# Spreading the links of an operand split over slots, and reading a counting row from PSUM in a relational graph convolution

## The chip, the cores and the metric

One core of a Trainium2 chip runs the whole program. The metric is the device time of one execution in microseconds.

## The reference

Two relational graph convolutions over 2500 nodes with 256 features, 80000 edges and 8 relations, then a residual and a layer norm:

```python
def _rgcn_layer(x, W, self_w, b, src, dst, edge_type, num_nodes):
    xW = jnp.einsum('ni,rio->rno', x, W)
    msg = xW[edge_type, src]
    agg = jax.ops.segment_sum(msg, dst, num_segments=num_nodes)
    return agg + x @ self_w + b
h = jax.nn.relu(_rgcn_layer(x, W1, self_w1, b1, src, dst, edge_type, N_NODES))
out = _rgcn_layer(h, W2, self_w2, b2, src, dst, edge_type, N_NODES)
return _layernorm(x + out, axis=-1)
```

The edges are sorted by `dst`, and low destinations have more of them than high ones.

## The kernel before

The 80000 edges are 625 tiles of 128. For each tile of the cold part, GpSimd gathers the 128 source rows from HBM (`gather`), VectorE makes a one-hot matrix of their (node, relation) keys (`make_onehots`), TensorE multiplies the two (`multiply_group`), and VectorE adds the product into `sums`; ten row buffers form a ring. The hot tiles (the first 160 in layer 1, 180 in layer 2) are done without a gather: for each, VectorE makes two comparison matrices, `spot` and the 960-wide `step`, TensorE multiplies them into count matrices (`build`), and these multiply the node table, which is held as three 16-bit parts (`dense`). The table gets its three parts in ten pieces (`split`, `spread_part`): ScalarE rounds a piece to bf16, TensorE copies it to PSUM through an identity, VectorE subtracts, ScalarE rounds the rest, TensorE copies, VectorE subtracts again. Both kinds of work share the first 245 (225) slots of a layer, one gathered tile a slot; each engine's program is a fixed order by slot. In layer 1 the pieces begin at slot 7, in layer 2 at slot 1, two slots to a piece. After the shared slots a loop does the remaining tiles and the dense transform of each block of 125 nodes.

Of the kernel before, what the change touches and what calls it, by code (L numbers as in the profile page):

```python
# [5 lines left out]
F32 = mybir.dt.float32  # L6
# [11 lines left out]
def gnn_resnorm(nc, x, src, dst, edge_type, w1, self_w1, b1, w2, self_w2, b2, out):  # L18
# [94 lines left out]
    def at_slots(layer, slots, shift):  # L113
# [4 lines left out]
                for layer in range(2)]  # L118

    LAND = 2  # L120
    SPLIT = [(P, k, min(k + LAND, KT - 1)) for k in range(0, KT - 1, LAND)] + [(KREST, KT - 1, KT)]
    SPLIT_FROM = [6, 0]

    split_at = [[[(c, j) for c in range(len(SPLIT)) for j in range(2) if SPLIT_FROM[layer] + 2 * c + 1 + j == slot]
                 for slot in range(MIXED[layer])] for layer in range(2)]
    hot_adds_at = [[[p for p in range(QUADS[layer]) if unit_slot[layer][(p + 1) * UNITS - 1] == slot]
                    for slot in range(MIXED[layer])] for layer in range(2)]
    quad_loads_at = [[[p for p in range(QUADS[layer]) if unit_slot[layer][(p + 1) * UNITS - 1] - 3 == slot]
                      for slot in range(MIXED[layer])] for layer in range(2)]
    steps_at = [[[b for b in range(MOST) if late[b] == layer and max(build_slot[b] - 2, TABLES_AT) == slot]  # L130
                 for slot in range(MIXED[layer])] for layer in range(2)]

    spots = []
    for p in range(QUADS[1]):
# [6 lines left out]
    with ExitStack() as ctx:  # L141
# [93 lines left out]
            bank = banks[PRODUCTS[phase][i % len(PRODUCTS[phase])]]  # L235
            return bank[:, 0:HALVES * COLS].rearrange("p (h c) -> p h c", h=HALVES)

        ps_iota = banks[2][:, 0:P]
        ps_part = banks[3][:, 0:LAND * D].rearrange("p (k d) -> p k d", d=D)
        ps_dense = banks[3][:, 0:HALVES * QUAD * CW].rearrange("p (h g c) -> p h g c", h=HALVES, g=QUAD)  # L240
        ps_out = banks[4][0:NODES, 0:D]
# [200 lines left out]
        def _(pool):  # L442
# [24 lines left out]
            for layer, table in enumerate((x, hidden)):  # L467
                if layer:
                    pool.wait_ge(transformed, F0 + NT)
                    pool.iota(count_to, [[1, STEPS]], base=0, channel_multiplier=0,  # L470
                              allow_small_or_imprecise_dtypes=True).then_inc(s_iota, 1)
                    pool.wait_ge(hidden_out, 16 * (F0 + NT))
                for i in range(MIXED[layer]):
                    if i % RING == 0:
                        pool.wait_ge(staged, STAGED[layer] + i // RING + 1)
                    pool.wait_ge(multiplied, M0 + BASE[layer] + i - RING + 1)
                    gather(table, i % RING, src_now[:, i // RING % 2, i % RING:i % RING + 1]).then_inc(landed[i % RING], 16)
                if layer == 0:
                    pool.wait_ge(s_width, 1)
                    passes = pool.value_load(scalars_row[0:1, WIDTH:WIDTH + 1], min_val=0, max_val=N * R) // COLS  # L480
                with pool.If(passes > 0):
                    pool.wait_ge(multiplied, M0 + BASE[layer] + MIXED[layer])
                    with pool.Fori(0, passes):
                        with pool.Fori(0, TILES):
                            pool.wait_ge(x_staged, 1)
                            pool.sem_clear(x_staged)
                            gather(table, 0, src_gen[:, 0:1]).then_inc(x_landed, 16)
                        pool.wait_ge(x_pass, 1)
                        pool.sem_clear(x_pass)
                        pool.dma_reset(range(x_landed.num, x_landed.num + 1))  # L490
                        pool.sem_clear(x_landed)
                        pool.nop().then_inc(x_reset, 1)

                    pool.wait_ge(x_over, layer + 1)
                with pool.Fori(0, LOOPS[layer]) as c:
                    for j in range(BODY):
                        i = MIXED[layer] + j
                        if i % RING == 0 or j == 0:
                            pool.reg_mov(need, BODY // RING * c + (STAGED[layer] + i // RING + 1))
                            pool.wait_ge(s_width, 1)  # L500
                            pool.wait_ge(staged, need)

                        pool.reg_mov(need, BODY * c + (M0 + BASE[layer] + i - RING + 1))  # L503
                        pool.wait_ge(s_width, 1)
                        pool.wait_ge(multiplied, need)
                        gather(table, i % RING, src_now[:, i // RING % 2, i % RING:i % RING + 1]).then_inc(landed[i % RING], 16)
# [14 lines left out]
        def _(pe):  # L521
# [123 lines left out]
            def spread_part(layer, c, j):  # L645
                many, a, z = SPLIT[c]
                pe.wait_ge([part_high, part_middle][j], PIECES_X * layer + c + 1)
                if j:
                    pe.wait_ge(rest_left, PIECES_X * layer + c + 1)
                elif c:  # L650
                    pe.wait_ge(parted, PIECES_X * layer + c)
                else:
                    pe.wait_ge(s_ident16, 1)
                pe.matmul(ps_part[0:many, 0:z - a, :], ident16[0:many, 0:many], parts_x[j][0:many, a:z, :],  # L654
                          start=True, stop=True).then_inc(spread_out, 1)
# [23 lines left out]
            for layer in range(2):  # L679
                for i in range(MIXED[layer]):  # L680
                    if i in closes[layer]:
                        multiply_group(layer, closes[layer][i])
                    if layer == 0 and i == 6:
                        turn_last()
                    if layer == 0 and i == 8:
                        turn_widest()
                    for b in builds_at[layer][i]:
                        build(b)
                    for u in units_at[layer][i]:
                        dense(layer, u)  # L690
                    for c, j in split_at[layer][i]:
                        spread_part(layer, c, j)
                pe.wait_ge(hot_added, QUAD * (layer * QUADS[0] + QUADS[layer]))
                pe.wait_ge(added, A0 + BASE[layer] + MIXED[layer])
# [59 lines left out]
        def _(act):  # L754
# [112 lines left out]
            def hot_work(layer):  # L867
                first, stop = layer * HOT[0], HOT[layer]
                for slot in range(MIXED[layer]):
                    for n in range(len(windows)):  # L870
                        if late[ends[n] - 1] == layer and build_slot[ends[n] - 1] + 1 == slot:
                            for i in range(CHUNKS):
                                evacuate(n, i)
                    for c, j in split_at[layer][slot]:
                        if j == 0:
                            split(layer, c, 0)
                            split(layer, c, 1)

            def clear_over(layer):
                act.wait_ge(parted, PIECES_X * (layer + 1))  # L880
# [73 lines left out]
        def _(dve):  # L954
# [34 lines left out]
            dve.wait_ge(s_limits, 2)  # L989
            dve.tensor_scalar(offset_f, least, float(R), ceiling, ALU.mult, ALU.min).then_inc(s_offset, 1)  # L990
            dve.wait_ge(s_iota, 1)
            dve.tensor_copy(ps_iota, count_first[:, 0:P]).then_inc(s_iota_ps, 1)
            dve.wait_ge(s_typ, 16)
            dve.scalar_tensor_tensor(out=key_f, in0=dst_list, scalar=float(R), in1=typ_list,
                                     op0=ALU.mult, op1=ALU.add).then_inc(s_key_f, 1)
# [71 lines left out]

            def make_onehots(buf, o):
                return dve.tensor_tensor(onehot[:, o:o + BATCH, :],  # L1069
                                         ps_iota[:, None, 0:COLS].broadcast_to((P, BATCH, COLS)),  # L1070
                                         key_now[:, buf, o:o + BATCH][:, :, None].broadcast_to((P, BATCH, COLS)),
                                         ALU.is_equal)

# [12 lines left out]
            def spot_tiles(k):  # L1086
                b, many = spots[k]
                if k >= 2:
# [1 line left out]
                t = tile_of[b]  # L1090
                marks = late_spot[:, t - HOT[0]:t - HOT[0] + many] if late[b] else hot_spot[:, t:t + many]
                dve.tensor_tensor(spot[:, k % 2 * SPOTS:k % 2 * SPOTS + many, :],  # L1092
                                  ps_iota[:, None, 0:P].broadcast_to((P, many, P)),
                                  marks[:, :, None].broadcast_to((P, many, P)),
                                  ALU.is_equal).then_inc(spotted, many)

            def step_tile(b):
                if b >= TR:
                    dve.wait_ge(built, b - TR + 1)
                if b == HOT[0]:  # L1100
                    dve.wait_ge(s_iota, 2)
                t = tile_of[b]
                at_step = late_step[:, t - HOT[0]:t - HOT[0] + 1] if late[b] else hot_step[:, t:t + 1]
                dve.tensor_scalar(step[b % TR], count_to, at_step, None, ALU.is_equal).then_inc(stepped, 1)  # L1104

            def split(layer, c, j):
                many, a, z = SPLIT[c]
                rest = landing[c % LANDINGS][0:many, 0:z - a, :]
                dve.wait_ge(spread_out, 2 * (PIECES_X * layer + c) + j + 1)
                dve.tensor_tensor([rest, parts_x[2][0:many, a:z, :]][j], rest, ps_part[0:many, 0:z - a, :],  # L1110
                                  ALU.subtract).then_inc([rest_left, parted][j], 1)

# [26 lines left out]
            for layer in range(2):  # L1139
# [12 lines left out]
                if layer:  # L1152
                    dve.wait_ge(transformed, F0 + NT)
                hot_adds = layer * QUAD * QUADS[0]
                for i in range(MIXED[layer]):
                    if i % BATCH == 0 and i + BATCH < MIXED[layer]:
                        ahead = i + BATCH
                        if ahead % RING == 0:
# [26 lines left out]
                            load_group_offsets(layer, g + LOAD)  # L1185
                    for b in steps_at[layer][i]:
                        step_tile(b)
                    for c, j in split_at[layer][i]:
                        split(layer, c, j)
                    for p in quad_loads_at[layer][i]:  # L1190
                        load_quad_offsets(layer, p)
                    for p in hot_adds_at[layer][i]:
                        add_quad(layer, p, A0 + T0 + closed[layer][i])
                        hot_adds += QUAD
                    if i % RING == RING - 1:
                        buf = i // RING % 2
                        dve.wait_ge(multiplied, M0 + T0 + i + 1)
                        stage(src_col, src_now, layer, i // RING + 2, buf).then_inc(staged, 1)
                        stage(key_col, key_now, layer, i // RING + 2, buf).then_inc(keyed, 1)
                if layer == 0:  # L1200
                    dve.wait_ge(s_width, 1)
                    passes = dve.value_load(scalars_row[0:1, WIDTH:WIDTH + 1], min_val=0, max_val=N * R) // COLS
# [3 lines left out]
                def general(p, first, stop, back):  # L1206
                    with dve.Fori(first, stop) as t:
# [1 line left out]
                        dve.tensor_copy(key_gen[:, 0:1], key_col[:, bass.ds(t, 1)]).then_inc(x_dve, 1)  # L1209
                        dve.wait_ge(x_dve, 1)  # L1210
                        dve.sem_clear(x_dve)
                        dve.tensor_scalar(onehot[:, 0, :], ps_iota[:, 0:COLS], shift[:, 0:1], key_gen[:, 0:1],
                                          ALU.add, ALU.is_equal).then_inc(x_hot, 1)
                        base = dve.value_load(offset_row[0:1, bass.ds(t, 1)], min_val=0, max_val=N * R)

# [78 lines left out]
```

## Time and profile before

| | before |
|---|---|
| median time | 1254.67 us (1254.44 to 1255.6, three runs) |
| profiled execution | 1253.97 us |
| its span in the trace | 1252.1 us |
| TensorE matmul busy | 1129.7 us (90%) |
| VectorE busy | 529.8 us (42%) |
| ScalarE busy | 340.2 us (27%) |
| GpSimd busy | 892.8 us (71%) |

The busy shares are means over stages: the shared slots of layer 1 lie at about 25 to 325 us, those of layer 2 at about 650 to 950 us. A GpSimd `DMA_INDIRECT` is the making of one gather's descriptors. PE is TensorE, DVE VectorE, ACT ScalarE, POOL GpSimd. L654 is the copy through the identity, L1110 the subtraction, L852 the rounding, L627 and L614 the products of gathered tiles, L1104 the 960-wide comparison.

### The profile page before, as it was taken

The page shows a single profiled execution, that of the slowest core. Times are in us where ns is not written, and L with a number is a line of the kernel's source. Part 1 is how long each engine was busy: PE and PEld are TensorE (multiplying, and loading weights), DVE is VectorE, ACT ScalarE, POOL GpSimd, SP SyncE. Part 2 cuts the span into 40 slices and gives each one's busy share as a digit, 9 for nine tenths or more (in the row PEclk, how much of TensorE's full clock was granted, in tenths as well). Part 3 has the DMA queues.
Part 4 walks back from the last instruction along what each step waited for, and adds up shares of the span by engine and source line. Part 5 has one row for each costly group of instructions (what it writes and reads, how often), then busy time and mean ns, then how long its engine had stood idle before and what let it go on. Part 6 is the DMA issues. An engine that isn't in the chain of part 4 may idle for free. (4 is left out here: it accounts for less than half of the span.)

```text
span 1252.1 us, 27538 instructions
## 1 busy us (share of the span) xinstructions
PE 1129.7 (90%) x8426; PEld 1016.4 (81%) x8427; DVE 529.8 (42%) x1488; ACT 340.2 (27%) x436; POOL 892.8 (71%) x936
## 2 busy tenths in 40 slices
PE   3778899998989999999976799999898999999998
PEld 3457788888979999988864689889898999998787
DVE  7965555445433333344325423233233333433432
ACT  4221111111355454322203500000014443432323
POOL 7557777777777777777735577777777777776775
PEclk9999999999979999998987999999997999999898
DMA  4354444444434444434424554555533444443444
GB/s 122 115 173 134 128 131 140 146 145 146 137 110 126 117 121 124 121 117 120 116 89 121 155 162 145 168 169 168 147 105 109 125 123 120 128 120 117 115 119 133
DMA packets 78437, 163.59 MB, mean 131 GB/s; under 512 B 16519, under 2 KB 48869, under 8 KB 78364
## 3 DMA queue, kind: packets, MB, share of 16 engines
q0 software_dynamic: 43680, 119.33, 33.1%
q1 hardware_dynamic: 34684, 43.27, 10.8%
q8 instruction: 47, 0.77, 0.3%
q14 instruction: 26, 0.21, 0.1%
HBM read 147.59 MB, written 14.95 MB: 130 GB/s over the span
## 5 line engine op out<-in xcount | busy, mean ns | idle before, releaser
L463 POOL DMA_INDIRECT rows<-in_x_dram,src_now x465 | 450.7, 969 | 172.8 <-issue 110.8
L463 POOL DMA_INDIRECT rows<-hidden,src_now x445 | 424.6, 954 | 158.1 <-issue 103.3
L1076 DVE TENSOR_TENSOR sums<-sums,bank 128x192 f32 x678 | 238.9, 352 | 537.5 <-PE bank L614 222.4
L598 PE MATMUL bank<-weights,packed 128*125 128x256 f32 x1216 | 302.7, 387 | 0.2
L627 PE MATMUL bank<-onehot,rows 128*128 128x96 f32 x1880 | 264.0, 289 | 19.3 <-DMA rows<-hidden,src_now 9.2
L674 PE MATMUL bank<-sums 128*128 128x192 f16 x2760 | 270.0, 248 | 9.9 <-DVE sums L1137 9.9
L614 PEld LDWEIGHTS bank<-onehot,rows 128*128 128x128 f32 x1760 | 241.9, 200 | 37.8 <-issue 19.7
L674 PEld LDWEIGHTS bank<-sums 128*128 128x128 bf16 x2760 | 238.4, 100 | 35.5 <-issue 12.1
L627 PEld LDWEIGHTS bank<-onehot,rows 128*128 128x128 f32 x1880 | 245.8, 205 | 24.6 <-issue 20.5
L614 PE MATMUL bank<-onehot,rows 128*128 128x96 f32 x1760 | 245.0, 283 | 19.0 <-DVE onehot L1069 6.5
L598 PEld LDWEIGHTS bank<-weights,packed 128*125 128x125 f32 x1216 | 216.8, 191 | 25.1 <-issue 0.6
L785 ACT ACTIVATE packed<-sums 128x1000 f32 (+1 forms) x76 | 153.5, 2023 | 200.7 <-DVE sums L1076 150.9
L1069 DVE TENSOR_TENSOR onehot<-bank,key_now 128x480 f32<-128x480 f32 x184 | 120.1, 653 | 61.4 <-PE bank L614 28.4
L641 PE MATMUL bank<-sums 128*128 128x480 bf16 x360 | 104.4, 383 | 24.4 <-DVE sums L1092 14.9
L863 ACT ACTIVATE sums<-bank 128x480 f16<-128x480 f32 x104 | 53.3, 565 | 208.4 <-PE bank L641 208.3
L805 ACT ACTIVATE sums<-cells 128x1920 f32<-128x1920 f32 (+3 forms) x12 | 35.4, 3002 | 239.2 <-PE bank L674 239.2
L1104 DVE TENSOR_SCALAR sums<-sums 128x960 bf16<-128x960 f16 x160 | 74.0, 488 | 8.3 <-issue 6.1
L641 PEld LDWEIGHTS bank<-sums 128*128 128x128 bf16 x360 | 34.8, 106 | 37.9 <-DVE sums L1092 21.9
L852 ACT ACTIVATE sums<-sums 128x512 bf16<-128x512 f32 (+2 forms) x44 | 25.1, 588 | 84.2 <-DVE sums L1110 78.7
L654 PE MATMUL bank<-sums,ident 128*128 128x512 bf16 (+2 forms) x44 | 17.8, 406 | 33.1 <-ACT sums L852 26.9
L654 PEld LDWEIGHTS bank<-sums,ident 128*128 128x128 bf16 (+1 forms) x44 | 4.4, 101 | 49.4 <-ACT sums L852 41.0
L573 PE MATMUL bank<-weights,own_t 128*125 128x256 f32 x160 | 41.2, 380 | 1.1 <-ACT own_t L797 1.1
(102 smaller groups left out, 395.8 us busy)
## 6 DMA issues: line engine op xcount, KB each, us to landing
quad_dram<-sums SPq DMA_DIRECT2D x40, 240.0 KB, 2.4
sums<-quad_dram SPq DMA_DIRECT2D x10, 960.0 KB, 5.3
rows<-in_x_dram,src_now POOLq DMA_INDIRECT x465
rows<-hidden,src_now POOLq DMA_INDIRECT x445
weights<-in_L_gnn_W_dram SPq DMA_DIRECT2D x16, 256.0 KB
own<-in_x_dram SPq DMA_DIRECT2D x20, 125.0 KB
hidden<-result SPq DMA_DIRECT2D x20, 125.0 KB
own<-hidden SPq DMA_DIRECT2D x20, 125.0 KB
```

The costliest lines, as they stand in the source:

```text
L463: return pool.indirect_dma_start(out=rows[:, buf, :], out_offset=None, in_=table, in_offset=bass.IndirectOffsetOnAxis(ap=index, axis=0))
L573: pe.matmul(ps_out[:, :], own_t[:, h, :], weights[:, R, h, :], start=start and h == 0, stop=False)
L598: mm = pe.matmul(ps_out[:, :], packed[:, h, r, :], weights[:, r, h, :], start=(h, r) == parts[0], stop=False)
L614: mm = pe.matmul(to[:, h, :], rows[:, buf, h * P:(h + 1) * P], onehot[:, buf, :], start=True, stop=True)
L627: mm = pe.matmul(to[:, h, :], rows[:, i % RING, h * P:(h + 1) * P], onehot[:, i % RING, :], start=i == first, stop=i == stop - 1)
L641: mm = pe.matmul(build_bank[n % 2 * CHUNKS + i][:, 0:CC], spot[:, spot_of[b], :], step[b % TR][:, i * CC:(i + 1) * CC], start=opens, stop= ...
L674: mm = pe.matmul(ps_dense[:, h, :, :], parts_x[part][0:K, k, h * P:(h + 1) * P], quads[p % NQ][0:K, :, k, :], start=k == 0 and part == 0, ...
L785: act.activation(packed[:, h, :, :], sums[:, h, bass.ds(n * NC, NC)].rearrange("p (m r) -> p r m", r=R), ACT.Copy).then_inc(packed_ready, 1)
L863: act.activation(quads[p % NQ][:, g, i * KC:(i + 1) * KC, :], build_bank[n % 2 * CHUNKS + i][:, 0:CC].rearrange("p (k c) -> p k c", k=KC), ...
L1069: return dve.tensor_tensor(onehot[:, o:o + BATCH, :], ps_iota[:, None, 0:COLS].broadcast_to((P, BATCH, COLS)), key_now[:, buf, o:o + BATCH ...
L1076: return dve.tensor_tensor(part, part, to, ALU.add)
L1104: dve.tensor_scalar(step[b % TR], count_to, at_step, None, ALU.is_equal).then_inc(stepped, 1)
```

## The change

The copies of a piece, which stood in neighbouring slots, now stand three slots apart and those of different pieces alternate; ScalarE's rounding is issued one slot before the copy that reads it, VectorE's subtraction at the start of the slot after it. One PSUM bank still serves all copies, so each copy waits for the subtraction before it in the new order. The staging of the next ten indices moves from the end of a slot to the start of the next, behind that subtraction. The counting row 0 to 959, in fp16, is copied whole to PSUM once. All comparisons against it that read PSUM now read it as fp16 instead of fp32; the 960-wide ones read it from there from the 117th tile on (44 in layer 1, 20 in layer 2), and from SBUF before that. The iota that refilled the SBUF row ahead of layer 2 is gone.

```diff
--- before.py
+++ after.py
@@ -119,16 +119,25 @@
 
     LAND = 2
     SPLIT = [(P, k, min(k + LAND, KT - 1)) for k in range(0, KT - 1, LAND)] + [(KREST, KT - 1, KT)]
-    SPLIT_FROM = [6, 0]
-
-    split_at = [[[(c, j) for c in range(len(SPLIT)) for j in range(2) if SPLIT_FROM[layer] + 2 * c + 1 + j == slot]
-                 for slot in range(MIXED[layer])] for layer in range(2)]
+    SPLIT_FROM = [6, 1]
+
+
+    SPREADS = [sorted((SPLIT_FROM[layer] + 2 * c + 3 * j, c, j) for c in range(len(SPLIT)) for j in range(2))
+               for layer in range(2)]
+    spread_before = {(c, j): SPREADS[0][n - 1][1:] if n else None for n, (_, c, j) in enumerate(SPREADS[0])}
+    spread_number = {(c, j): n + 1 for n, (_, c, j) in enumerate(SPREADS[0])}
+
+    def parts_at(layer, slot):
+        return [(c, j) for s, c, j in SPREADS[layer] if s == slot]
+
     hot_adds_at = [[[p for p in range(QUADS[layer]) if unit_slot[layer][(p + 1) * UNITS - 1] == slot]
                     for slot in range(MIXED[layer])] for layer in range(2)]
     quad_loads_at = [[[p for p in range(QUADS[layer]) if unit_slot[layer][(p + 1) * UNITS - 1] - 3 == slot]
                       for slot in range(MIXED[layer])] for layer in range(2)]
     steps_at = [[[b for b in range(MOST) if late[b] == layer and max(build_slot[b] - 2, TABLES_AT) == slot]
                  for slot in range(MIXED[layer])] for layer in range(2)]
+
+    IN_SBUF = ends[QUAD * (QUADS[0] // 2) - 1]
 
     spots = []
     for p in range(QUADS[1]):
@@ -235,7 +244,7 @@
             bank = banks[PRODUCTS[phase][i % len(PRODUCTS[phase])]]
             return bank[:, 0:HALVES * COLS].rearrange("p (h c) -> p h c", h=HALVES)
 
-        ps_iota = banks[2][:, 0:P]
+        ps_count = banks[2].bitcast(F16)[:, 0:STEPS]
         ps_part = banks[3][:, 0:LAND * D].rearrange("p (k d) -> p k d", d=D)
         ps_dense = banks[3][:, 0:HALVES * QUAD * CW].rearrange("p (h g c) -> p h g c", h=HALVES, g=QUAD)
         ps_out = banks[4][0:NODES, 0:D]
@@ -467,8 +476,6 @@
             for layer, table in enumerate((x, hidden)):
                 if layer:
                     pool.wait_ge(transformed, F0 + NT)
-                    pool.iota(count_to, [[1, STEPS]], base=0, channel_multiplier=0,
-                              allow_small_or_imprecise_dtypes=True).then_inc(s_iota, 1)
                     pool.wait_ge(hidden_out, 16 * (F0 + NT))
                 for i in range(MIXED[layer]):
                     if i % RING == 0:
@@ -645,10 +652,11 @@
             def spread_part(layer, c, j):
                 many, a, z = SPLIT[c]
                 pe.wait_ge([part_high, part_middle][j], PIECES_X * layer + c + 1)
-                if j:
-                    pe.wait_ge(rest_left, PIECES_X * layer + c + 1)
-                elif c:
-                    pe.wait_ge(parted, PIECES_X * layer + c)
+                if spread_before[c, j]:
+                    left, taken = spread_before[c, j]
+                    pe.wait_ge([rest_left, parted][taken], PIECES_X * layer + left + 1)
+                elif layer:
+                    pe.wait_ge(parted, PIECES_X * layer)
                 else:
                     pe.wait_ge(s_ident16, 1)
                 pe.matmul(ps_part[0:many, 0:z - a, :], ident16[0:many, 0:many], parts_x[j][0:many, a:z, :],
@@ -688,7 +696,7 @@
                         build(b)
                     for u in units_at[layer][i]:
                         dense(layer, u)
-                    for c, j in split_at[layer][i]:
+                    for c, j in parts_at(layer, i):
                         spread_part(layer, c, j)
                 pe.wait_ge(hot_added, QUAD * (layer * QUADS[0] + QUADS[layer]))
                 pe.wait_ge(added, A0 + BASE[layer] + MIXED[layer])
@@ -871,10 +879,8 @@
                         if late[ends[n] - 1] == layer and build_slot[ends[n] - 1] + 1 == slot:
                             for i in range(CHUNKS):
                                 evacuate(n, i)
-                    for c, j in split_at[layer][slot]:
-                        if j == 0:
-                            split(layer, c, 0)
-                            split(layer, c, 1)
+                    for c, j in parts_at(layer, slot + 1):
+                        split(layer, c, j)
 
             def clear_over(layer):
                 act.wait_ge(parted, PIECES_X * (layer + 1))
@@ -989,7 +995,7 @@
             dve.wait_ge(s_limits, 2)
             dve.tensor_scalar(offset_f, least, float(R), ceiling, ALU.mult, ALU.min).then_inc(s_offset, 1)
             dve.wait_ge(s_iota, 1)
-            dve.tensor_copy(ps_iota, count_first[:, 0:P]).then_inc(s_iota_ps, 1)
+            dve.tensor_copy(ps_count.bitcast(F32), count_first.bitcast(F32)).then_inc(s_iota_ps, 1)
             dve.wait_ge(s_typ, 16)
             dve.scalar_tensor_tensor(out=key_f, in0=dst_list, scalar=float(R), in1=typ_list,
                                      op0=ALU.mult, op1=ALU.add).then_inc(s_key_f, 1)
@@ -1067,7 +1073,7 @@
 
             def make_onehots(buf, o):
                 return dve.tensor_tensor(onehot[:, o:o + BATCH, :],
-                                         ps_iota[:, None, 0:COLS].broadcast_to((P, BATCH, COLS)),
+                                         ps_count[:, None, 0:COLS].broadcast_to((P, BATCH, COLS)),
                                          key_now[:, buf, o:o + BATCH][:, :, None].broadcast_to((P, BATCH, COLS)),
                                          ALU.is_equal)
 
@@ -1090,23 +1096,21 @@
                 t = tile_of[b]
                 marks = late_spot[:, t - HOT[0]:t - HOT[0] + many] if late[b] else hot_spot[:, t:t + many]
                 dve.tensor_tensor(spot[:, k % 2 * SPOTS:k % 2 * SPOTS + many, :],
-                                  ps_iota[:, None, 0:P].broadcast_to((P, many, P)),
+                                  ps_count[:, None, 0:P].broadcast_to((P, many, P)),
                                   marks[:, :, None].broadcast_to((P, many, P)),
                                   ALU.is_equal).then_inc(spotted, many)
 
             def step_tile(b):
                 if b >= TR:
                     dve.wait_ge(built, b - TR + 1)
-                if b == HOT[0]:
-                    dve.wait_ge(s_iota, 2)
                 t = tile_of[b]
                 at_step = late_step[:, t - HOT[0]:t - HOT[0] + 1] if late[b] else hot_step[:, t:t + 1]
-                dve.tensor_scalar(step[b % TR], count_to, at_step, None, ALU.is_equal).then_inc(stepped, 1)
+                dve.tensor_scalar(step[b % TR], count_to if b < IN_SBUF else ps_count, at_step, None, ALU.is_equal).then_inc(stepped, 1)
 
             def split(layer, c, j):
                 many, a, z = SPLIT[c]
                 rest = landing[c % LANDINGS][0:many, 0:z - a, :]
-                dve.wait_ge(spread_out, 2 * (PIECES_X * layer + c) + j + 1)
+                dve.wait_ge(spread_out, 2 * PIECES_X * layer + spread_number[c, j])
                 dve.tensor_tensor([rest, parts_x[2][0:many, a:z, :]][j], rest, ps_part[0:many, 0:z - a, :],
                                   ALU.subtract).then_inc([rest_left, parted][j], 1)
 
@@ -1152,7 +1156,15 @@
                 if layer:
                     dve.wait_ge(transformed, F0 + NT)
                 hot_adds = layer * QUAD * QUADS[0]
+                assert MIXED[layer] % RING
                 for i in range(MIXED[layer]):
+                    for c, j in parts_at(layer, i - 1):
+                        split(layer, c, j)
+                    if i and i % RING == 0:
+                        buf = (i - 1) // RING % 2
+                        dve.wait_ge(multiplied, M0 + T0 + i)
+                        stage(src_col, src_now, layer, i // RING + 1, buf).then_inc(staged, 1)
+                        stage(key_col, key_now, layer, i // RING + 1, buf).then_inc(keyed, 1)
                     if i % BATCH == 0 and i + BATCH < MIXED[layer]:
                         ahead = i + BATCH
                         if ahead % RING == 0:
@@ -1185,18 +1197,11 @@
                             load_group_offsets(layer, g + LOAD)
                     for b in steps_at[layer][i]:
                         step_tile(b)
-                    for c, j in split_at[layer][i]:
-                        split(layer, c, j)
                     for p in quad_loads_at[layer][i]:
                         load_quad_offsets(layer, p)
                     for p in hot_adds_at[layer][i]:
                         add_quad(layer, p, A0 + T0 + closed[layer][i])
                         hot_adds += QUAD
-                    if i % RING == RING - 1:
-                        buf = i // RING % 2
-                        dve.wait_ge(multiplied, M0 + T0 + i + 1)
-                        stage(src_col, src_now, layer, i // RING + 2, buf).then_inc(staged, 1)
-                        stage(key_col, key_now, layer, i // RING + 2, buf).then_inc(keyed, 1)
                 if layer == 0:
                     dve.wait_ge(s_width, 1)
                     passes = dve.value_load(scalars_row[0:1, WIDTH:WIDTH + 1], min_val=0, max_val=N * R) // COLS
@@ -1209,7 +1214,7 @@
                         dve.tensor_copy(key_gen[:, 0:1], key_col[:, bass.ds(t, 1)]).then_inc(x_dve, 1)
                         dve.wait_ge(x_dve, 1)
                         dve.sem_clear(x_dve)
-                        dve.tensor_scalar(onehot[:, 0, :], ps_iota[:, 0:COLS], shift[:, 0:1], key_gen[:, 0:1],
+                        dve.tensor_scalar(onehot[:, 0, :], ps_count[:, 0:COLS], shift[:, 0:1], key_gen[:, 0:1],
                                           ALU.add, ALU.is_equal).then_inc(x_hot, 1)
                         base = dve.value_load(offset_row[0:1, bass.ds(t, 1)], min_val=0, max_val=N * R)
 
```

## Rows read from the trace of the kernel before

**Rows 1.** Waits, 660 to 715 us: engine, what waited for; total us, times, longest
```profile
POOL rows L463 <- PE bank L627: 19.4, 9, 4.5
...
PE bank L654 <- ACT sums L852: 9.3, 10, 1.3
...
PE bank L654 <- DVE sums L1110: 4.1, 3, 1.8
```

**Rows 2.** Stretches: us, busy of PE, PEld, DVE, ACT, POOL (instructions), PEclk, DMA, GB/s
```profile
40.00:60.00 20.00, 13.90 (x83) 8.50 (x82) 18.52 (x43) 6.67 (x12) 10.47 (x11) 1.00 0.46 136
...
250.00:300.00 50.00, 46.56 (x440) 42.37 (x438) 23.21 (x65) 8.93 (x18) 38.11 (x40) 0.97 0.50 148
...
680.00:700.00 20.00, 12.58 (x63) 7.25 (x63) 13.63 (x28) 10.30 (x22) 8.92 (x10) 0.91 0.55 170
```

**Rows 3.** Instruction groups by shape on VectorE
```profile
L1104 DVE TENSOR_SCALAR sums<-sums 128x960 bf16<-128x960 f16 x160 | 74.0, 488 | 8.3 <-issue 6.1 <-PE bank L641 2.1
...
L1110 DVE TENSOR_TENSOR sums<-sums,bank 128x512 bf16<-128x512 f32 x18 | 12.3, 681 | 5.5 <-PE bank L654 5.5
...
L1104 DVE TENSOR_SCALAR sums<-sums,late_step 128x960 bf16<-128x960 f16 x20 | 10.1, 514 | 0.8 <-issue 0.8
```

## Prediction

> In the first twenty-odd slots of each layer the gathers, which set the pace of the shared stage later, fall behind. Later GpSimd starts a gather every 1.25 us (40 in 50 us) with DVE busy 46% of the stretch; in the second layer's stretch it makes only 10 in 20 us, in the first layer's 11 [rows 2]. In 55 us at the start of layer 2 GpSimd waits 19.4 us for the products of TensorE, which itself stands 9.3 us for ScalarE's copy and 4.1 us for VectorE's subtraction, both links of the split [rows 1].
>
> The change gives each link a slot of its own, so most of these 13.4 us of waits should go. Not all comes back: VectorE is busy 13.6 of 20 us there, and 18.5 of 20 us in layer 1's stretch [rows 2], where the spreading takes no work from it. I give layer 2 about 6 us and layer 1 about 2 us; both last to the end, since what follows runs at the pace of the gathers or of TensorE, with no slack that the earlier start would be lost in.
>
> The comparisons from PSUM: 488 and 514 ns now [rows 3], 64 of them move. As the bound, at the rate of the 512-wide operation with a PSUM operand (681 ns, 1.33 ns an element) they would take 1.28 us, so 0 to 0.8 us more each. I take 0.2 us: 4 us more of VectorE in layer 2's twenty, 9 us in layer 1's forty-four, where it is half idle; nearly nothing on the path, and a microsecond of it in layer 2. The removed iota lies in a wait for the stores of hidden. Sum: 1254.7 - 6 - 2 + 1 = about 1247.5 us.
>
> The Trainium skill (VectorE: DVE Perf Modes, "Why PSUM operands drop a tier") says that a PSUM operand in 16 bits still gets two elements a cycle; by the 120-cycle constant of its cycle table an estimate for one is 0.63 us. No row here shows such a read.
>
> The strongest way to the other side: the PSUM reads do take 1.28 us, VectorE gets 16 us more in layer 2's opening, fills it, and the split gains nothing: then the time is 1259 us.
>
> I predict 1247.5 us, range 1239 to 1255; faster by over 0.2% 0.76, within 0.2% 0.15, slower 0.09.

## The result

| | before | after |
|---|---|---|
| median time | 1255.55 us (16 runs) | 1251.83 us (16 runs) |
| ratio, 95% interval | | 0.9975 [0.9964, 0.9986] |
| profiled execution's span | 1252.1 us | 1248.9 us |
| VectorE busy | 529.8 us | 542.2 us |
| TensorE matmul busy | 1129.7 us | 1125.4 us |

The runs of before are new ones on the same chip as those of after. The change is faster by 3.7 us, 0.25%; the forecast was 7.2 us.

### The profile page after: what moved, and what is told of

It is laid out like the page before. It is cut to its first block and busy times, and to the rows that moved or that the text cites. A ratio compares the mean times of both kernels' runs of the same rounds, so it can differ in the third digit from the quotient of the medians.

```text
span 1248.9 us, 27537 instructions
## 1 busy us (share of the span) xinstructions
PE 1125.4 (90%) x8426; PEld 1014.1 (81%) x8427; DVE 542.2 (43%) x1488; ACT 341.5 (27%) x436; POOL 889.2 (71%) x935
## 5 line engine op out<-in xcount | busy, mean ns | idle before, releaser
L472 POOL DMA_INDIRECT rows<-in_x_dram,src_now x465 | 448.8, 965 | 175.3 <-issue 106.8
L472 POOL DMA_INDIRECT rows<-hidden,src_now x445 | 423.8, 952 | 171.5 <-issue 104.2
L1082 DVE TENSOR_TENSOR sums<-sums,bank 128x192 f32 x678 | 238.9, 352 | 531.0 <-PE bank L621 219.8
L634 PE MATMUL bank<-onehot,rows 128*128 128x96 f32 x1880 | 262.6, 288 | 20.5 <-DMA rows<-hidden,src_now 9.7
L682 PE MATMUL bank<-sums 128*128 128x192 f16 x2760 | 270.2, 248 | 10.0 <-DVE sums L1141 10.0
L682 PEld LDWEIGHTS bank<-sums 128*128 128x128 bf16 x2760 | 238.6, 100 | 36.4 <-issue 13.6
L634 PEld LDWEIGHTS bank<-onehot,rows 128*128 128x128 f32 x1880 | 243.2, 203 | 27.2 <-issue 22.1
L1075 DVE TENSOR_TENSOR onehot<-bank,key_now 128x480 f32<-128x480 f16 x184 | 120.1, 653 | 63.6 <-PE bank L621 22.8
L648 PE MATMUL bank<-sums 128*128 128x480 bf16 x360 | 103.2, 380 | 25.5 <-DVE sums L1098 14.4
L648 PEld LDWEIGHTS bank<-sums 128*128 128x128 bf16 x360 | 34.9, 106 | 37.9 <-DVE sums L1098 21.1
L1108 DVE TENSOR_SCALAR sums<-sums 128x960 bf16<-128x960 f16 x116 | 52.3, 482 | 2.7 <-issue 2.4
L662 PE MATMUL bank<-sums,ident 128*128 128x512 bf16 (+2 forms) x44 | 16.9, 383 | 27.8 <-DVE sums L1114 19.6
L974 DVE CAST src_now<-src_col 128x10 uint32<-128x10 uint16 (+1 forms) x94 | 18.2, 194 | 51.4 <-PE bank L634 50.3
```

What stands on the lines that cost most here:

```text
L472: return pool.indirect_dma_start(out=rows[:, buf, :], out_offset=None, in_=table, in_offset=bass.IndirectOffsetOnAxis(ap=index, axis=0))
L634: mm = pe.matmul(to[:, h, :], rows[:, i % RING, h * P:(h + 1) * P], onehot[:, i % RING, :], start=i == first, stop=i == stop - 1)
L648: mm = pe.matmul(build_bank[n % 2 * CHUNKS + i][:, 0:CC], spot[:, spot_of[b], :], step[b % TR][:, i * CC:(i + 1) * CC], start=opens, stop= ...
L682: mm = pe.matmul(ps_dense[:, h, :, :], parts_x[part][0:K, k, h * P:(h + 1) * P], quads[p % NQ][0:K, :, k, :], start=k == 0 and part == 0, ...
L1075: return dve.tensor_tensor(onehot[:, o:o + BATCH, :], ps_count[:, None, 0:COLS].broadcast_to((P, BATCH, COLS)), key_now[:, buf, o:o + BATC ...
L1082: return dve.tensor_tensor(part, part, to, ALU.add)
```

## The profile after

Line numbers have moved: the copy through the identity is L662 (L654 before), the subtraction L1114 (L1110), the comparison L1108 (L1104), the gather L472 (L463), the products of gathered tiles L634 (L627). First the waits of the opening of layer 2, 660 to 715 us (what waited for what: us in total, times, longest), to read against [rows 1]:

```profile
POOL rows L472 <- PE bank L634: 15.3, 9, 4.8
...
PE bank L662 <- DVE sums L1114: 11.3, 13, 1.8
...
ACT sums L860 <- DVE sums L1114: 3.8, 5, 1.6
```

ScalarE no longer ends any wait of a copy's matmul in this stretch (one weight load still waits 2.2 us for it); what is left is the wait for the subtraction that frees the one PSUM bank, 11.3 us instead of 4.1. So TensorE's wait at this line fell from 13.4 to 11.3 us, and GpSimd's wait for TensorE from 19.4 to 15.3 us.

The same stretches as in [rows 2] (us, busy of PE, PEld, DVE, ACT, POOL with instructions, granted clock, DMA share, GB/s):

```profile
40.00:60.00 20.00, 14.96 (x86) 8.91 (x86) 19.59 (x44) 6.78 (x12) 11.03 (x11) 1.00 0.53 144
...
250.00:300.00 50.00, 46.30 (x437) 41.80 (x435) 27.04 (x65) 8.56 (x17) 35.58 (x39) 0.97 0.48 142
...
680.00:700.00 20.00, 13.68 (x72) 8.44 (x72) 16.05 (x32) 10.52 (x22) 8.75 (x10) 0.91 0.49 139
```

From 40 to 60 us VectorE is now full (19.6 of 20 us). From 250 to 300 us it is busy 27.0 us instead of 23.2, and GpSimd makes one gather fewer. The comparisons, as in [rows 3] (instruction group by shape, count, busy us, mean ns of one, idle before):

```profile
L1108 DVE TENSOR_SCALAR sums<-sums 128x960 bf16<-128x960 f16 x116 | 52.3, 482 | 2.7 <-issue 2.4 <-PE bank L648 0.3
L1108 DVE TENSOR_SCALAR sums<-bank,sums 128x960 bf16<-128x960 f16 x44 | 30.8, 711 | 5.5 <-issue 4.3 <-PE bank L648 1.2
...
L1108 DVE TENSOR_SCALAR sums<-bank,late_step 128x960 bf16<-128x960 f16 x20 | 14.0, 711 | 0.8 <-issue 0.8
```

A comparison that reads PSUM takes 711 ns; one that reads SBUF has a median of 464 ns and a mean near 485.

Where the time went is read from the starts of single gathers in the timeline. The gathers of a layer are numbered from 0, so that 45 gathers stand before the 45th. The table gives how far each kernel's n-th gather of a layer starts from that of before, in us (negative is earlier), and the time of two stretches of gathers:

| | layer 1: 60th | 190th | 220th | last slot | 190th to 220th | layer 2: first | 45th | first to 45th |
|---|---|---|---|---|---|---|---|---|
| before | 0 | 0 | 0 | 0 | 38.7 us | 0 | 0 | 73.8 us |
| after | -4.3 | -3.0 | 0.0 | 0.0 | 41.7 us | +1.2 | -3.5 | 69.1 us |

Layer 1 gets ahead in its opening and gives all of it back between the 190th and the 220th gather. Layer 2 gains 4.7 us in its opening and keeps it.

Between the layers 1.2 us are lost. Part of that is the iota that is gone. From ScalarE's last write of `result` to the first gather of layer 2 it is 3.26 us before and 3.75 us after:

```profile
648.38 0.93 POOL L470 IOTA sums<- 128x960 f16 x1 [15.70 <-PE bank L746]
648.38 0.38 ACT L816 ACTIVATE result<-bank 125x256 f32<-125x256 f32 x1 [9.23 <-PE bank L746]
...
651.64 0.97 POOL L463 DMA_INDIRECT rows<-hidden,src_now  x1 [2.33 <-DMA hidden<-result]
```

```profile
649.14 0.38 ACT L824 ACTIVATE result<-bank 125x256 f32<-125x256 f32 x1 [9.23 <-PE bank L754]
...
652.89 0.95 POOL L472 DMA_INDIRECT rows<-hidden,src_now  x1 [19.60 <-DMA hidden<-result]
```

In all eight traces it is 3.25 to 3.28 us where the iota is kept (three kernels) and 3.75 to 3.77 us where it is gone (five).

## Experiments

All ratios are against runs of the kernel before on the same chip, with 95% intervals. The first four kernels shared one chip (before: 1254.13 us), the last two another (before: 1257.84 us).

### The spread alone

The changed kernel with these edits. The row still lies in PSUM as fp16, and the one-hots and `spot` read it there. The staging stays moved.

```diff
@@ step_tile
+                if b == HOT[0]:
+                    dve.wait_ge(s_iota, 2)
-                dve.tensor_scalar(step[b % TR], count_to if b < IN_SBUF else ps_count, at_step, None, ALU.is_equal).then_inc(stepped, 1)
+                dve.tensor_scalar(step[b % TR], count_to, at_step, None, ALU.is_equal).then_inc(stepped, 1)
@@ GpSimd, ahead of layer 2
+                    pool.iota(count_to, [[1, STEPS]], base=0, channel_multiplier=0,
+                              allow_small_or_imprecise_dtypes=True).then_inc(s_iota, 1)
```

> The links of the split are spread as in the change, but all 960-wide comparisons read the counting row from SBUF, and the iota ahead of layer 2 is kept. In the change's trace the gathers of layer 1 run 4.3 us ahead of the kernel before from the 60th on and the lead is gone at the 220th; layer 2 gains about 5 us of its own and keeps them. Theory A (the slower PSUM comparisons, 711 ns against about 470, eat the lead of layer 1 in its last hundred slots): the lead at the 240th gather stays 3 to 4 us and the time is 7 to 8 us below before (ratio 0.994). Rival B (the later slots lose the lead by themselves, from TensorE's own pace and its clock, whatever the comparisons read): no lead at the 240th gather, time about 4 us below before (0.997).

Measured: 1246.48 us, ratio 0.9936 [0.9911, 0.9961], 7.65 us below before. The gathers of layer 1 are 1.6 us ahead at the 190th, 1.4 us at the 220th and 1.4 us at the 240th: almost nothing is given back there. The lead that is kept is smaller than theory A had it (3 to 4 us). It was smaller from the start, 3.0 us at the 60th: this trace has a granted clock of 0.93 from 48 to 72 us, while those with a lead of 4.3 to 4.4 us at the 60th gather have 1.00. Layer 2 gains 6.8 us. The comparisons, all from SBUF:

```profile
L1112 DVE TENSOR_SCALAR sums<-sums 128x960 bf16<-128x960 f16 x160 | 73.8, 487 | 8.2 <-issue 7.0 <-PE bank L650 1.1
L1112 DVE TENSOR_SCALAR sums<-sums,late_step 128x960 bf16<-128x960 f16 x20 | 9.8, 501 | 0.8 <-issue 0.8
```

### The reads from PSUM alone

The kernel before with these edits (and every other `ps_iota` renamed to `ps_count`, the wait for the second iota gone):

```diff
-        ps_iota = banks[2][:, 0:P]
+        ps_count = banks[2].bitcast(F16)[:, 0:STEPS]
...
+    IN_SBUF = ends[QUAD * (QUADS[0] // 2) - 1]
...
-                    pool.iota(count_to, [[1, STEPS]], base=0, channel_multiplier=0,
-                              allow_small_or_imprecise_dtypes=True).then_inc(s_iota, 1)
...
-            dve.tensor_copy(ps_iota, count_first[:, 0:P]).then_inc(s_iota_ps, 1)
+            dve.tensor_copy(ps_count.bitcast(F32), count_first.bitcast(F32)).then_inc(s_iota_ps, 1)
...
-                dve.tensor_scalar(step[b % TR], count_to, at_step, None, ALU.is_equal).then_inc(stepped, 1)
+                dve.tensor_scalar(step[b % TR], count_to if b < IN_SBUF else ps_count, at_step, None, ALU.is_equal).then_inc(stepped, 1)
```

> The split as in the kernel before; the counting row in PSUM as fp16, comparisons from the 117th tile on read it there, and no iota ahead of layer 2. Theory A: slower than before by 3 to 4 us (1.003), with the gathers of layer 1 late by 3 us at the 240th, and perhaps 1 us more in layer 2. Rival B: within 1 us of before.

Measured: 1267.28 us, ratio 1.0102 [1.0074, 1.013], 13.2 us above before. The direction is theory A's, the size is three times what it expected. In its trace layer 1's gathers are 3.4 us late at the 140th, before nearly all of the PSUM reads, 5.1 at the 190th and 6.5 at the 220th; layer 2's first is 8.2 us late and its 45th 13.4. So about 3 us come in the slots of layer 1 that hold the reads and 5.2 us in layer 2's opening. The rest is in this trace but not at the reads: 2.8 us between the 70th and the 90th gather, about 1 us at the start, and 1.7 us between the layers, 0.5 of it at the missing iota. Two of these parts go with TensorE's granted clock. From the 70th to the 90th gather, before and here (columns as in [rows 2]):

```profile
124.70:152.30 27.60, 25.61 (x232) 21.85 (x232) 13.12 (x33) 4.13 (x8) 19.78 (x21) 1.00 0.43 131
```

```profile
125.65:156.08 30.43, 28.55 (x238) 24.43 (x236) 12.91 (x33) 4.13 (x8) 19.39 (x21) 0.92 0.40 119
```

And from the first to the 45th gather of layer 2:

```profile
651.64:725.48 73.84, 52.21 (x342) 38.95 (x342) 34.21 (x73) 28.87 (x48) 43.43 (x46) 0.82 0.49 145
```

```profile
659.84:738.83 78.99, 57.29 (x331) 42.92 (x335) 38.02 (x73) 28.92 (x48) 42.83 (x46) 0.72 0.44 136
```

In both stretches TensorE's matmuls take longer at a lower clock by about as much as the stretch is longer (2.9 of 2.8 us, and 5.1 of 5.2). Why the clock was lower is open.

### The change, with PSUM reads in layer 2 alone

```diff
-    IN_SBUF = ends[QUAD * (QUADS[0] // 2) - 1]
+    IN_SBUF = HOT[0]
```

> The change, but in layer 1 all 160 comparisons read SBUF; only layer 2's twenty read PSUM. Theory A: 7 to 8 us below before (0.994), 3 to 4 us below the change. Rival B: as the change, 4 us below before (0.997).

Measured: 1248.51 us, ratio 0.9952 [0.9934, 0.9971], 5.6 us below before, less than the 7 to 8 us of theory A and more than the 4 us of its rival. In the trace the lead of layer 1 is -3.1 us at the 190th gather, -2.9 at the 220th and -2.8 at the 240th: kept, as theory A has it and its rival not. The miss is in layer 2, where first to 45th takes 70.0 us against 67.0 with the spread alone: twenty PSUM reads cost 3 us there in the profiled runs, and 2 us in the medians, where the missing iota has its 0.5 us too. The same stretch with the spread alone, and here:

```profile
650.68:717.67 66.99, 48.92 (x342) 37.03 (x346) 33.60 (x73) 29.63 (x48) 43.51 (x46) 0.85 0.52 160
```

```profile
649.55:719.50 69.95, 50.87 (x338) 39.26 (x342) 37.45 (x73) 29.52 (x48) 42.97 (x45) 0.81 0.51 154
```

Of the 3 us, 2 are matmuls that take longer at a lower clock, and 1 is time in which TensorE stands.

### The change, with all comparisons from PSUM

```diff
-    IN_SBUF = ends[QUAD * (QUADS[0] // 2) - 1]
+    IN_SBUF = 0
```

> The change, but all 180 comparisons read PSUM, 116 more of them in layer 1, at 0.24 us more each (28 us of VectorE, 25 us of it in slots up to the 130th). Theory A: VectorE's extra time costs wherever it is put: layer 1 loses its early lead too, and the time is 1 to 8 us above before's less layer 2's gain, that is at least 3 us above the change (1.000 or more against before). Rival B: what is lost early is absorbed by the pace of the later slots, time within 1.5 us of the change (0.997 to 0.998).

Measured: 1265.62 us, ratio 1.0092 [1.0063, 1.0122], 11.5 us above before. The gathers of layer 1 are 7.0 us late at the 60th, where the change is 4.3 us ahead, and 14.2 us late at the 220th. The later slots absorb nothing, as theory A has it. The size is more than the 1 to 8 us it gave before taking off layer 2's gain.

### The spread alone, with late comparisons cut in three

```diff
-                dve.tensor_scalar(step[b % TR], count_to, at_step, None, ALU.is_equal).then_inc(stepped, 1)
+                third = STEPS // 3
+                cuts = [0, STEPS] if b < IN_SBUF else [0, third, 2 * third, STEPS]
+                for n, (u, v) in enumerate(zip(cuts, cuts[1:])):
+                    mark = dve.tensor_scalar(step[b % TR][:, u:v], count_to[:, u:v], at_step, None, ALU.is_equal)
+                mark.then_inc(stepped, 1)
```

> The spread alone, with every comparison from SBUF (1246.5 us against 1254.1 in the last runs), but each of the 64 comparisons that the change moves to PSUM is made in three instructions of 320 columns from SBUF. By the pitch of back-to-back ones (0.84 us for two of 960, so about 0.37 for each one more, 0.25 of it the columns at four to the cycle of the rate 960 columns in 0.25 us: an estimate from these rows) three thirds take about 0.24 us more of VectorE than one whole, what the read from PSUM adds (711 against 470 ns). Theory A1 (the time that VectorE is held is what costs, PSUM itself nothing): as the change, 4 us below before (0.9965 to 0.998), with the lead of layer 1 gone after the 190th gather and layer 2 gaining about 4 us. Rival A2 (something in reading PSUM, as against TensorE's writes or ScalarE's reads there, costs beyond VectorE's time): as the spread alone, 7 to 8 us below before (0.9936).

Measured: 1254.2 us, ratio 0.998 [0.9965, 0.9995]. Nothing more is read from PSUM than with the spread alone, and yet more than half of the gain is gone. In its timeline on VectorE (start us, us, instruction) three thirds take 0.71 to 0.96 us, 0.79 in the median, where one PSUM read takes 0.71; two triples 1.36 to 1.48, where two PSUM reads take 1.33:

```profile
213.60 0.73 DVE L1115 TENSOR_SCALAR sums<-sums 128x320 bf16<-128x320 f16 x3
...
219.07 1.46 DVE L1115 TENSOR_SCALAR sums<-sums 128x320 bf16<-128x320 f16 x6
...
283.05 0.85 DVE L1115 TENSOR_SCALAR sums<-sums 128x320 bf16<-128x320 f16 x3
```

So the triples hold VectorE longer than the reads that they stand for: over the whole program it is busy 547.1 us, against 542.2 in the changed kernel and 528.9 with the spread alone. Its gathers are 3.1 us ahead at the 190th and 0.1 us late at the 220th, as those of the change; layer 2 gains 2.0 us, less than the 4 us expected. This is on theory A1's side. The rival's 7 to 8 us are outside the interval.

### The change again, on that chip

The kernel is unedited.

> The change as it is, on the same chip as the kernel with thirds. Both theories: 3 to 5 us below before (0.997). Under A1 within 1.5 us of the kernel with thirds, under A2 3 to 4 us above it.

Measured: 1251.54 us, ratio 0.9958 [0.9943, 0.9974]. It lies 2.7 us below the thirds, which is more than the 1.5 us of A1, and on the side where A2 had not put it. It also lies 6.3 us below before, where both theories had 3 to 5. The profiled run of this series was its slowest (1256.35 us), with more stretches at the lower clock in layer 1, so its gathers are late as a whole; its 190th to 220th takes 41.8 us.

The two stretches in all kernels, from the same starts of gathers (the middle column: where the late comparisons read, or how they are made):

| | what the late comparisons do | 190th to 220th, layer 1 | first to 45th, layer 2 |
|---|---|---|---|
| before | SBUF | 38.7 us | 73.8 us |
| spread alone | SBUF | 38.9 | 67.0 |
| PSUM in layer 2 alone | SBUF in layer 1, PSUM in layer 2 | 38.9 | 70.0 |
| the change | PSUM | 41.7 | 69.1 |
| the change again | PSUM | 41.8 | 70.1 |
| all from PSUM | PSUM | 41.6 | 70.0 |
| thirds | three in SBUF | 41.9 | 71.8 |
| PSUM alone, no spread | PSUM | 40.2 | 79.0 |

## Why the prediction was wrong

**The main cause.** The change is two changes that work against each other: the links of the split are spread over slots, and 64 of the 960-wide comparisons read their counting row from PSUM, which takes VectorE longer. With the spread alone the kernel took 1246.5 us against 1254.1 (7.65 us faster, ratio 0.9936); with the reads from PSUM alone it took 1267.3 us (13.2 us slower, ratio 1.0102). Together they gave 3.7 us (0.9975), and 0.9958 in a second series: by these ratios the rest of the change ate 0.22 to 0.39% of the time, 3 to 5 of the 7.65 us. About 0.5 us of that is the iota that was taken out, the rest the slower comparisons. The intervals of the ratios reach up to 0.9961 for the spread alone and down to 0.9943 for the change, so the times alone leave the size loose; the starts of single gathers below carry it.

**The spread, forecast at 8 us: the size right, the way to it not.** The forecast was 6 us from layer 2's opening and 2 us from layer 1's. With the spread alone the first 45 gathers of layer 2 took 67.0 us instead of 73.8, and layer 1 ended its shared slots 1.4 us early. But the forecast had most of TensorE's waits at the copies of the split go, 13.4 us in 55 us of layer 2's opening. They mostly stayed: 9.2 us with the spread alone and 11.3 us in the changed kernel, now for the subtraction that frees the only PSUM bank. Of the 6.8 us that layer 2's opening gained with it, 3.3 are matmuls that took less time (48.9 us instead of 52.2, 342 matmuls in both, mean granted clock 0.85 and 0.82); the rest is less standing of TensorE. That the sum came out at 8 us is in part luck.

**The time of one read from PSUM, forecast at 0.2 us more: right.** It takes 711 ns where SBUF takes 464 in the median, 0.25 us more. Two back to back take 1.33 us, so one more each 0.62 us. The Trainium skill (VectorE: DVE Perf Modes, "Why PSUM operands drop a tier") says that an operand in PSUM allows two 16-bit elements a cycle at most, where SBUF allows four; the trace agrees, with those 0.62 us beside the 0.63 us estimated from that page's cycle table.

**The step that failed: "nearly nothing on the path".** The forecast put 1 us for the 64 slower comparisons, none of it in layer 1, since VectorE is busy only 23 of 50 us there. The traces show 3 us in layer 1 alone: from the 190th to the 220th gather the changed kernel takes 41.7 us; with the layer's comparisons back in SBUF, and all else as changed, 38.9. In layer 2 the twenty cost 2 to 3 us instead of 1: the first 45 gathers take 69.1 and 70.0 us in kernels with them, 67.0 with the spread alone.

**The iota, forecast at nothing.** It was to lie in a wait for the stores of `hidden`. From the last result of layer 1 to the first gather of layer 2 it is 3.25 to 3.28 us in the three kernels that keep it and 3.75 to 3.77 us in the five without it: taking it out cost 0.5 us. Why is open.

**Why a half idle engine had no room.** The share is a mean over bursts. Each window group of the hot tiles ends with four additions and opens with new comparison matrices, and VectorE does them in a fixed order. This is the burst in the changed kernel (timeline, start us, us, instruction; L1141 is the four additions, L1098 `spot`, L1082 the addition of a gathered product, L1108 the 960-wide comparison, L1075 the one-hots, L648 the count matrices, L682 the product with the node table, L634 that of gathered tiles):

```profile
280.99 1.44 DVE L1141 TENSOR_TENSOR sums<-sums,bank 128x96 f32 x4 [0.45 <-PE bank L682]
282.35 0.68 DVE L1098 TENSOR_TENSOR sums<-bank,sums 128x512 bf16<-128x512 f16 x1
282.95 0.34 DVE L1082 TENSOR_TENSOR sums<-sums,bank 128x192 f32 x1
283.21 0.71 DVE L1108 TENSOR_SCALAR sums<-bank,sums 128x960 bf16<-128x960 f16 x1
283.83 0.65 DVE L1075 TENSOR_TENSOR onehot<-bank,key_now 128x480 f32<-128x480 f16 x1
...
284.02 0.96 PE L648 MATMUL bank<-sums 128*128 128x480 bf16 x2 [1.69 <-DVE sums L1098]
...
284.40 0.70 DVE L1108 TENSOR_SCALAR sums<-bank,sums 128x960 bf16<-128x960 f16 x1
...
284.77 1.65 PE L682 MATMUL bank<-sums 128*128 128x192 f16 x9
...
285.29 0.71 DVE L1108 TENSOR_SCALAR sums<-bank,sums 128x960 bf16<-128x960 f16 x1
...
286.21 1.01 PE L648 MATMUL bank<-sums 128*128 128x480 bf16 x2
...
287.96 1.06 PE L634 MATMUL bank<-onehot,rows 128*128 128x96 f32 x8
```

VectorE works without a pause from 281.0 to 286.0 us, and TensorE stands 1.69 us until the first comparison matrices are there. In the late slots of layer 1, from the 120th to the 244th gather, TensorE stands before these count matrices five times. In the changed kernel that is 9.6 us (the one put down to "issue" has no releaser in the profile):

```profile
PE bank L648 <- DVE sums L1098: 7.6, 4, 2.0
...
PE bank L648 <- issue: 2.0, 1, 2.0
```

With the layer's comparisons back in SBUF it is 8.5 us:

```profile
PE bank L648 <- DVE sums L1098: 8.5, 5, 1.8
```

**And the clock.** TensorE's granted clock has two levels here, full speed (2.4 GHz) and half (1.2 GHz). Much of the burst above ran at half speed. From the four additions to TensorE's next product of gathered tiles it took 7.0 us. In a second profiled run of the same kernel it ran at full speed and took 5.4:

```profile
285.42 1.44 DVE L1141 TENSOR_TENSOR sums<-sums,bank 128x96 f32 x4 [0.45 <-PE bank L682]
...
288.45 0.56 PE L648 MATMUL bank<-sums 128*128 128x480 bf16 x2 [1.69 <-DVE sums L1098]
...
288.86 0.91 PE L682 MATMUL bank<-sums 128*128 128x192 f16 x9
...
290.83 1.06 PE L634 MATMUL bank<-onehot,rows 128*128 128x96 f32 x8
```

With the spread alone it is 5.3 us, and before the change 5.1. So in this one burst the slower comparisons cost 0.1 to 0.3 us and the lower clock 1.6. The loss over all the late slots divides more evenly. From the 120th to the 244th gather, in the changed kernel and then with the layer's comparisons back in SBUF (us, busy of PE, PEld, DVE, ACT, POOL with instructions, granted clock, DMA share, GB/s):

```profile
189.51:350.71 161.20, 149.13 (x1415) 135.76 (x1413) 85.54 (x209) 38.10 (x52) 118.32 (x124) 0.97 0.47 139
```

```profile
189.40:347.90 158.50, 148.00 (x1417) 135.17 (x1415) 75.84 (x210) 38.45 (x52) 120.14 (x125) 0.98 0.47 141
```

Of the 2.7 us, 1.1 are the same matmuls taking longer and 1.6 are more standing of TensorE. The extra time at the lower clock comes at like places. From 234 to 246 us the granted clock is 0.86 in the changed kernel, in its second run, and with each late comparison made in three instructions; with every comparison from PSUM, where the gathers run 14 us later, it is 0.86 from 246 to 258 us. The two kernels with the spread and layer 1's comparisons in SBUF have 1.00 from 234 to 246. In the changed kernel, and then with the spread alone:

```profile
234.00:246.00 12.00, 10.04 (x82) 8.64 (x83) 6.96 (x16) 2.06 (x4) 9.26 (x10) 0.86 0.44 129
```

```profile
234.00:246.00 12.00, 10.55 (x103) 9.37 (x102) 7.49 (x21) 2.06 (x4) 9.02 (x10) 1.00 0.46 140
```

That VectorE's delays brought the lower clock about is likely from this, but not shown.

The gathers, which pace these slots, feel it through TensorE, up to ten slots later, since ten row buffers form a ring. From 120 to 325 us GpSimd waits in the changed kernel, and in the kernel with the spread alone:

```profile
POOL rows L472 <- PE bank L634: 19.4, 40, 1.7
```

```profile
POOL rows L472 <- PE bank L636: 10.6, 23, 1.5
```

**It is VectorE's time, as far as can be seen.** With every comparison left in SBUF, but the same 64 made in three instructions each, which take 0.79 us as a triple, the kernel took 1254.2 us (ratio 0.998 [0.9965, 0.9995]), and the 190th to the 220th gather took 41.9 us. So the loss comes without a single one of these reads from PSUM. The match is not exact: this kernel holds VectorE 18.3 us longer than the spread alone does, the changed kernel 13.4 us, and by the ratios they lose 0.44% and 0.22 to 0.39%. No part of the loss has to be put down to PSUM itself; a small one is not excluded.

**Open.** The reads from PSUM cost 13.2 us without the spread and 3 to 5 us with it. Over the whole program TensorE's matmuls take 1138.0 us with the reads alone and 1129.7 before, with the same number of matmuls within six: 8.3 us of the difference are matmuls at a lower granted clock. In layer 2's opening, 5.2 us longer, the mean granted clock was 0.72 instead of 0.82, and between the 70th and the 90th gather of layer 1, where none of these reads stands, 0.92 instead of 1.00. What lowered it was not traced. The spread also moved the staging of the indices, and no run takes the two apart.

## What to carry to other kernels

A busy share of a half says nothing of an engine that works through bursts in a fixed order: look in the timeline at the longest stretch without a pause, and whether another engine waits for results inside it, before calling an added quarter of a microsecond free. Compare such stretches at the same granted clock: here one burst took 7.0 us at half clock and 5.4 at full, and the added instructions' share of that was small. When one change holds two, take them apart: here one part was worth 7.65 us, and the other took 3 to 5 of them back. Moving a small operand to PSUM took this fast comparison of 16-bit data from 0.47 to 0.71 us; time one instance of it before moving 64.

## What the runs showed of the hardware

The comparisons that read SBUF lengthen the making of gathers beside them. Of the 465 `DMA_INDIRECT` of layer 1, most take 0.95 us, and 39 take more than 1 us before. In the changed kernel it is 29, and none of those from the 130th gather to the 244th, where the comparisons read PSUM; before it is 9 there. With all comparisons from PSUM it is 2 of the 465, and the mean is 957 ns instead of 969. An example with the spread alone:

```profile
286.49 0.47 DVE L1112 TENSOR_SCALAR sums<-sums 128x960 bf16<-128x960 f16 x1
286.60 1.18 POOL L472 DMA_INDIRECT rows<-in_x_dram,src_now  x1 [0.30 <-issue]
```

A one-hot comparison of 480 columns in fp32 takes 653 ns whether its PSUM operand is read as fp32 or as fp16.
